# Layer 1 attention: the value product of a pair in one go on the odd heads, and key projection ahead of value projection on the even heads

### What is the reference?

```python
x = x + tanh(g_xattn[0]) * L0_xattn(layernorm(x), ctx, ctx, mask, ...)
x = x + tanh(g_ffn[0])   * L0_ffn(layernorm(x), ternary weight, ...)
x = x + tanh(g_xattn[1]) * L1_xattn(layernorm(x), ctx, ctx, fside, Wq, Wk, Wv, Wp)
x = x + tanh(g_ffn[1])   * L1_ffn(layernorm(x), gate, up, down, ...)   # nvfp4 fake quantization

def L1_xattn(queries, keys, values, attn_bias, Wq, Wk, Wv, Wp):   # 16 heads of 64
    q, k, v = split_heads(queries @ Wq.T), split_heads(keys @ Wk.T), split_heads(values @ Wv.T)
    weights = softmax(q @ k.T * 256 ** -0.5 + attn_bias)
    return merge_heads(weights @ v) @ Wp.T
```

### What was edited?

The list of chunks per turn becomes none on even turns and all eight on odd turns. A list `MADE` gives the order in which TensorE makes the units of a turn: key unit, then value unit on even turns; value unit, then key unit on odd turns (turn 1 has a key unit alone). ScalarE still takes the units in the order of before (value unit in the turn itself, key unit at the start of the next turn), and now waits for the unit's own place in TensorE's order rather than for a running count.

```diff
-L1 = Layer("l1", 2, 64, (range(0, 4), range(4, 8)))
+L1 = Layer("l1", 2, 64, (range(0), range(0, 8)))
...
+MADE = [LATE[t] + MIDST[t] if t % 2 == 0 else MIDST[t] + LATE[t] for t in range(HEADS)]
+PLACE = {unit: SK // (2 * P) + n for n, unit in enumerate(
+    [("V", 0, tp) for tp in range(3)] + [unit for units in MADE for unit in units] + [("W", i, 0) for i in range(TURNS)])}
...
                     if t < L1.side:
-                        for unit in FILL[t]:
+                        for unit in MADE[t]:
                             fill(L1, unit)
                     else:
                         weigh_values(L1, t // L1.side - 1, L1.chunks[t % L1.side])
-                        for unit in MIDST[t] + LATE[t]:
+                        for unit in MADE[t]:
...
-            taken = [SK // (2 * P)]
 
             def take(unit):
 
                 kind, n, part = unit
                 bank = banks[bank_of(L1, unit)]
-                taken[0] += 1
-                act.wait_ge(G["j"], taken[0])
+                act.wait_ge(G["j"], PLACE[unit] + 1)
```

### What did one profiled run look like?

One profiled execution on the slowest core, in us unless ns is written; L12 is line 12 of the kernel. 1 busy time (PEld: TensorE's weight loads), 2 busy tenths in 40 slices (PEclk: granted clock), 3 DMA queues, 4 the chain that ended last, 5 costly groups with the idle time before them and its releaser, 6 DMA issues.

```text
span 191.0 us, 4232 instructions; the slowest of 8 cores (187.8 to 191.0 us)
## 1 busy us (share of the span) xinstructions
PE 175.1 (92%) x1653; PEld 143.5 (75%) x1654; DVE 142.7 (75%) x321; ACT 120.6 (63%) x212; POOL 59.8 (31%) x70
## 2 busy tenths in 40 slices
PE   7468999999898999999999999999999998987793
PEld 7236887777676789888887888878788877885682
DVE  3037899979699987884869788766687896395993
ACT  5343869999966056369465776747667696176430
POOL 8009560000857920000004633426224555200000
PEclk9969999999999999999999999999999999999999
DMA  4883979989979600000000000000003200000000
GB/s 121 172 243 84 208 179 207 208 201 293 310 238 266 264 7 0 0 0 3 2 0 5 0 0 3 0 0 5 0 0 129 94 2 3 0 3 0 0 3 27
DMA packets 5251, 15.68 MB, mean 82 GB/s; under 512 B 1008, under 2 KB 2032, under 8 KB 4336
## 3 DMA queue, kind: packets, MB, share of 16 engines
q1 hardware_dynamic: 4800, 15.21, 29.0%
q10 hardware_dynamic: 432, 0.20, 0.5%
HBM read 11.09 MB, written 0.13 MB: 59 GB/s over the span
## 4 chain that ended last, share of the span: by engine, by line
PE 52%; DVE 18%; SPq 11%; DMA 9%; issue 4%; ACT 3%; POOL 2%; DVEq 0%; POOLq 0%; ACTq 0%
SPq L373 10%; PE ps_j L538 7%; PE ps_t L549 7%; PE ps_t L555 7%; PE ps_s L614 7%; PE ps_o L665 6%; DMA t_wk<-wk_dram 5%; DMA t_ctxT<-ctxT_dram 5%; PE ps_s L538 3%; PE ps_j L549 2%; PE ps_t L806 2%; PE ps_s L711 2%; PE ps_s L831 2%; PE ps_o L538 2%; POOL t_wk_lo L417 1%
## 5 line engine op out<-in xcount | busy, mean ns | idle before, releaser
L892 ACT ACTIVATE t_probs<-t_probs,t_negmax 128x1024 f32<-128x1024 f32 x32 | 37.0, 1155 | 8.2 <-DVE t_negmax L1137 8.1
L904 ACT ACTIVATE t_pt<-ps_t 128x512 f32<-128x512 f32 x43 | 24.0, 597 | 12.2 <-PE ps_t L555 12.0
L555 PE MATMUL ps_t<-t_ident,t_probs 128*128 128x128 f32 x216 | 29.9, 276 | 0.8 <-DVE t_pt L1157 0.8
L555 PEld LDWEIGHTS ps_t<-t_ident,t_probs 128*128 128x128 f32 x216 | 24.3, 140 | 6.7 <-issue 3.1
L665 PE MATMUL ps_o<-t_pt,t_v 128*64 128x128 f32 (+1 forms) x416 | 23.1, 279 | 0.9 <-DVE t_attn L1171 0.9
L1137 DVE CUSTOM_DVE_ANT_0 t_probs<-ps_s,t_mask_bias 128x1024 f32<-128x1024 f32 x16 | 19.4, 1219 | 2.3 <-PE ps_s L598 2.2
L665 PEld LDWEIGHTS ps_o<-t_pt,t_v 128*64 128x64 f32 (+1 forms) x416 | 16.5, 124 | 5.3 <-issue 4.2
L484 POOL TENSOR_TENSOR t_w_fp<-t_w_fp,t_wblk 128x512 bf16<-128x512 bf16 x12 | 12.7, 1059 | 24.6 <-DVE t_w_fp L1390 24.6
L1137 DVE CUSTOM_DVE_ANT_0 t_probs<-ps_s,t_fside 128x1024 f32<-128x1024 f32 x16 | 19.4, 1215 | 0.4 <-PE ps_s L614 0.4
L457 POOL TENSOR_SCALAR t_rec_wide<-t_rec 128x128 f32<-128x128 f32 x12 | 4.1, 344 | 44.1 <-DVE t_rec L1148 27.8
L727 PE MATMUL ps_t<-t_clock 128*128 128x128 bf16 x214 | 14.2, 233 | 2.8 <-POOL t_clock L397 1.0
(11 more groups left out here) (253 smaller groups left out, 434.0 us busy)
## 6 DMA issues: line engine op xcount, KB each, us to landing
t_w_raw<-w_ff_dram SPq DMA_DIRECT2D x3, 1024.0 KB, 12.1
t_k<-t_k_hi SPq DMA_DIRECT2D x16, 128.0 KB, 2.4
t_k<-t_k_lo SPq DMA_DIRECT2D x16, 128.0 KB, 2.4
t_wk<-wk_dram SPq DMA_DIRECT2D x1, 1024.0 KB, 9.4
t_wq<-wq_dram SPq DMA_DIRECT2D x1, 1024.0 KB, 11.2
t_wv<-wv_dram SPq DMA_DIRECT2D x1, 1024.0 KB, 14.4
t_wp<-wp_dram SPq DMA_DIRECT2D x1, 1024.0 KB, 7.0
t_ctxT<-ctxT_dram SPq DMA_DIRECT2D x2, 256.0 KB, 4.4
```

What stands on the lines that cost most here:

```text
L555: mm = pe.transpose(bank[:, i * P:(i + 1) * P], piece, eye)
L892: act.activation(probs[:, t % NB, :], probs[:, t % NB, :], ACT.Exp, scale=-1.0, bias=negmax[:, n, t:t + 1], accum_out=den[:, n, t:t + 1]). ...
L904: act.activation(pt[:, g % 2, t % L.side, chunks, :].rearrange("p c q -> p (c q)"), turn_bank(L, t, half)[0], ACT.Copy).then_inc(s["copyac ...
```

### How long did it take before?

| | |
|---|---|
| median of 3 runs | 192.98 us (192.6 to 194.39) |
| profiled execution, its own time | 192.83 us |
| its span on the slowest core (core 6; the others 187.8 to 190.5) | 191.0 us |
| TensorE matmul busy | 175.1 us, 92% of the span |
| VectorE busy | 142.7 us, 75% |
| ScalarE busy | 120.6 us, 63% |
| GpSimd busy | 59.8 us, 31% |
| mean granted TensorE clock of that core | 0.991 |

### Faster or slower?

The edit cost 1.2% of the run time.

The kernel became slower: 195.46 us as the median of four runs (194.69 to 196.13), beside 192.79 us for the kernel before (four runs, 192.45 to 194.39). The ratio is 1.0122, 95% interval 1.0087 to 1.0157, or 2.35 us (1.7 to 3.0). The medians in this document are over all executions of a kernel, while ratios, and the differences in us worked out from them, leave out the few slow executions, in which the cores of a die had a lower granted clock. The profiled execution took 195.79 us, with a span of 194.0 us on its slowest core (core 4).

A forecast was written before the change was run, and what follows sets the result against it. TensorE, busy 10.00 of 10 us in layer 1's attention, was taken as the bound. Stalls of 4.25 us less 0.7 (last pair) and 0.3 (fewer switches) add 3.25 to 192.98: 196.2 us, between 194.3 and 197.8.

The forecast's parts named there:

- Main cause: Layer 1 attention, even turns 2 to 10: the next turn's transposes wait for ScalarE's copy of the value unit; five stalls, 4.25 us.
- Size of the stall: Bank free 0.92 us after the last value matmul starts, TensorE ready after 0.12, handoff 0.05: about 0.85 us per turn.
- the handoff from ScalarE back to TensorE: After ScalarE's copy frees the bank, the handoff adds some 0.05 us to each stall.
- ScalarE's earlier work ends before the value unit does: In the turns that stall, ScalarE is done with its earlier work in time, so this adds nothing to the stall.
- What a joined product saves: One change of matmul kind fewer per pair of turns, at under 0.1 us each: 0.3 us gained in all.
- Last pair: Turn 14's 0.95 us wait for VectorE's product goes, but turn 15's transposes wait for ScalarE's copies: 0.7 us gained.
- The condition named for no loss: Strongest way to no loss: copy half as costly, 2.1 us in all; tail gains 0.95, switches 0.6: 193.5 us.

### Why was the prediction right in its main step and undersized one term?

The forecast was slower, 196.2 us with a range of 194.3 to 197.8; the kernel took 195.46 us, beside 192.79 before. The loss of 1.22% has an interval of 0.87% to 1.57%, so that it is over 1% is likely and not certain.

**Main cause, confirmed.** The kernel became slower because on five even heads the value unit is now the last thing TensorE writes before the next head's transposes, which need the same PSUM bank: they wait for ScalarE to copy the unit out, and nothing else covers the copy. The forecast said so. The trace has this wait five times, 4.0 us in all by the profile's brackets, and all eight cores show it. With the value unit in another bank, all else kept, the kernel took 190.99 us for 195.46, and the five waits were gone. With the reordering alone, without the joined product, it took 197.47 us for 192.95.

**Size of the stall, close.** The forecast gave 0.85 us each and 4.25 in all. From matmul start to matmul start it is 0.94 us in four cases (0.96 in the chain of waits, with the transposes behind it). The part that was too low is the handoff from ScalarE back to TensorE: put at 0.05 us, it measured 0.14 (copy ends 122.18, transposes start 122.32). The first of the five is 1.09 us. There the forecast's step that ScalarE's earlier work ends before the value unit does, and so adds nothing, was wrong: on turn 2 its exponentials came late, and it turned to the copy only 0.48 us after the last value matmul had started, against 0.32 on a later even turn. In all the stalls are 4 x 0.94 + 1.09 = 4.85 us.

**What a joined product saves, undersized; this step failed.** The forecast allowed 0.3 us in all for one change of matmul kind fewer per pair of heads, at under 0.1 us each. It is 0.32 us for every pair: the value product took 1.02 us twice in two halves and takes 1.90 in one go, and the value unit took 1.62 us behind a product and takes 1.44 behind a key unit. For the six pairs of turns 2 to 13 that is 1.9 us, six times the allowance. Two timed kernels share the new order and differ in the product alone, 197.47 us split and 195.46 joined. By their ratios they differ by 1.9 us (1.0 to 2.8), by their traces by 2.4; both figures also hold what joining does for the last pair.

**Last pair, right size.** The forecast was 0.7 us, from a wait of 0.95 for VectorE less a new wait for ScalarE. By the trace it is 0.74 us: the wait of 0.95 became 0.36, and the product there is 0.14 shorter. That the 0.36 us are a wait for ScalarE is inferred from the times of its copy; the profile names nothing. With only the last pair's product joined, in the kernel before, the gain timed was 0.46 us, with an interval that reaches from 0 to 0.9.

**The sum.** 4.85 - 1.9 - 0.74 = 2.2 us; the trace has 2.17 us more from the first transposes of layer 1 to the output projection (85.62 to 163.68 before, 86.41 to 166.64 after), and the timed runs 2.35. The forecast had 3.25. A stall priced 0.6 too low hid part of a saving priced 1.6 too low, and that the two errors run against each other is luck.

**The condition named for no loss** was a copy at half its cost together with 0.95 us from the last pair and 0.6 from the joins. The joins did give more than it asked for (1.9 us), but the last pair gave 0.74 and the copy cost its full 0.94 to 1.09, and the loss stayed.

### What carries over to other kernels?

When work on a saturated TensorE is reordered, ask of every block what must leave its PSUM bank before the next block in the new order can write it, and price the stall from start to start of the matmuls: here a copy of 0.60 us cost 0.94. Look at each turn for other work of the copying engine: on turn 2, ScalarE's late exponentials made it 1.09. Joining two halves of a product was worth 0.32 us a pair here, and it paid once the bank of the unit that then stands last was changed: 190.99 us, beside 192.95 before. Two edits in one change should be priced one by one: here the order alone cost 4.25 us and joining the product on top gave about 1.9 back.

### What did the runs show of the hardware that was not expected?

The same 32 matmuls of the value product took 2.04 us as two blocks and 1.90 as one (1.97 where the block's first matmul had to wait for a bank that ScalarE had just copied). The same 12 matmuls of a value unit took 1.62 to 1.64 us directly behind a value product and 1.43 to 1.45 behind a key unit or the small transpose that ends an odd product. The key unit shows the same: 1.58 to 1.60 us directly behind a product (with the order changed alone), 1.39 or 1.40 behind transposes. What in the engine makes this difference was not tested. The eight transposes took 0.87 us behind a value or key unit, 1.02 behind scores and 1.06 after a stall. A value matmul is recorded 0.28 us long and the next one starts after 0.12, so 0.16 us of a stall are hidden by the recorded end and show up in the block behind it.
